# Expert biases folded the other way round, routing slots summed by TensorE a step later, pads issued in pairs, last result parts halved

## The chip, the cores and the metric

One core of one Trainium2 chip (trn2) runs the whole program as one launch. The metric is device microseconds (us); lower is better.

## The reference, cut to what matters

X has 32 sequences of 256 tokens of 128 channels (8192 tokens). Four layers are added to it in turn, each on a layer norm of X: attention; a feed-forward layer whose expert is chosen per sequence; a linear recurrence with a gate; and a routed layer with 8 experts, two of them for each token. The change touches the last, and one bias of the second.

```
    x = x + _L0_attn_ref(_layernorm(x, axis=-1), L0_attn_qkv_w, L0_attn_qkv_b, L0_attn_proj_w, L0_attn_proj_b)
...
        reasoned = jnp.einsum('bsf,bfh->bsh', h, w2) + b2[sel][:, None, :]
        out = reasoned @ Wo + bo
        return hidden_states + 0.3 * out
...
        logits = _ln(xf, router_ln_scale, router_ln_bias) @ router_w.T + router_b
        probs = jax.nn.softmax(logits, axis=-1)
        topw, topi = jax.lax.top_k(probs, K)
        topw = topw / jnp.sum(topw, axis=-1, keepdims=True)
...
        def expert(ls, lb, W1, B1, W2, B2):
            h = jax.nn.gelu(_ln(xf, ls, lb) @ W1.T + B1, approximate=False)
            return h @ W2.T + B2
        ys = jax.vmap(expert)(expert_ln_scale, expert_ln_bias, w1, b1, w2, b2)
        out = jnp.einsum('te,etd->td', gates, ys)
```

## The kernel before, in words

Attention comes first and isn't touched. Then `mixers_and_experts` does the other three layers. Its engines are written out by hand, one block each, and meet at semaphores; an engine waits in its own order.

**Setup and fold.** Routing and expert tables are prepared. `fold(e)` (TensorE L1870-1897, VectorE L1625-1642) turns expert e's raw W1 and W2 and takes the expert's norm scale and bias into W1 and B1: B1_e += W1_e.T bias_e, by 4 products of 128x1, each with a block of W1T as the stationary side. Three experts are folded per step in steps 0 and 1, two in step 2.

**Steps.** 16 groups of 512 tokens (4 tiles of 128) go through a pipeline of steps k. In step k TensorE turns the normed rows of group k-1 (feed-forward), k-3 (recurrence) and k-5 (router), computes the feed-forward of k-1 (`first_product`, `second_product`), the logits of k-5 (`router`) and the values and gates of k-3 (`values_gates`). ScalarE does GELUs, gates and the scaling of norms. VectorE adds residuals, takes norm statistics (`norm_stats`, `rsqrts`), scans the recurrence (`scan`, L1457), picks the two best experts (`best_two(k-5)`) and turns ranks into slots (`places(k-6)`). GpSimd scatters each token's row twice into `sorted_rows` in HBM, at those slots.

A slot is the expert's running count (SX), plus the same-column tokens before in this group, plus a rank inside the tile. TensorE's `ranks(g)` (L1862-1868) makes ranks and tile totals by two bf16 products in the middle of `values_gates`; `places` (L1516-1541) copies the totals, scans them with the running count, and adds, multiplies and reduces to slots. `second_product` adds the bias row b2 per tile by a one-row product (L1828) behind each tile's two products (L1826).

**Planning.** At the groups in LEVELS the running counts are kept (HD). Lists of 256-row tiles are made of them: list A (16 tiles, of groups up to 10) and list B (the other 55). `ER * CAP` rows leave room so that each expert's rows end in a pad of empty rows.

**Slots.** 71 tiles go through a second pipeline, slot s: `expert_turn(s)`, `expert_first(s-1)`, `expert_second(s-2)`. The last groups' routing is done in between: `ranks` in slots 0, 2 and 4. SyncE (SP) loads each tile's rows and its expert's weights into a ring of 5 (`load`, L1073 and L1074, each behind two values read from lists); behind loads 8 to 15 it also writes the pad of one expert (L1111). Load 16 waits for all pads. GpSimd scatters results to `results`. When enough tiles are done, parts of `results` (PARTS_BACK) are read, added to X (L1729, L1731) and stored; the last two parts, of 8 and 4 tiles, wait for all 71 tiles and are loaded half by SP and half by ScalarE's queue (L1353).

## Time and profile before

| | |
|---|---|
| median of 3 runs | 1040.19 us (1039.39 to 1040.78) |
| the profiled execution | 1039.36 us, its span 1037.6 us |
| TensorE busy | 925.7 us (89%) |
| VectorE busy | 725.1 us (70%) |
| ScalarE busy | 654.9 us (63%) |
| GpSimd busy | 513.8 us (50%) |
| attention | to 463 us |
| setup and fold, pipeline filling | 463 to 547 us |
| steps in regular rhythm | 547 to 686 us |
| last steps, first slots | 686 to 745 us |
| slots of tiles | 745 to 1018 us |
| last results back, added, stored | 1018 to 1037.6 us |

Times in the text are from the span's start. PE is TensorE's matmul side, PEld its weight loads, DVE VectorE, ACT ScalarE, POOL GpSimd, SP SyncE with its DMA queue. The profiler's matmul rows overlap a little, so that a price is read from one start to the next. A float32 product appears as two matmul records.

### The profile page before, as it was taken

To read this page: it belongs to the slowest core of one execution; us is meant where nothing else is said; L and a number is where in the kernel's file an instruction comes from. 1 tells how busy PE (TensorE), PEld (TensorE's weight loads), DVE (VectorE), ACT (ScalarE), POOL (GpSimd) and SP (SyncE) were. 2 spreads that over 40 slices of the span, in tenths; PEclk is the share of its full clock that TensorE was granted. 3 is DMA by queue.
4 is the path that set the end of the run, shared out by engine and by line. 5 is a ranking of instruction groups with operands and counts; after the bars stand their busy time and mean duration, and the time that the engine had idled before them with its cause. 6 is when DMAs were issued, how large, how long until landed. Compare 5 with 4: busy or idle time off the path is not lost.

```text
span 1037.6 us, 24800 instructions
## 1 busy us (share of the span) xinstructions
PE 925.7 (89%) x7911; PEld 654.4 (63%) x7911; DVE 725.1 (70%) x2128; ACT 654.9 (63%) x1433; POOL 513.8 (50%) x808
## 2 busy tenths in 40 slices
PE   2699999999999999978899888896798999999992
PEld 0244444444444444447777777774688999999991
DVE  6789888888898888625479888988853333343444
ACT  2178888888888888863578788784443444444440
POOL 5566666666665553000003665554677555555552
PEclk9889999999999999996999999987899999999997
DMA  7322223322222322006111222211455544566875
GB/s 206 95 64 65 68 66 89 84 70 71 64 66 65 106 66 64 3 4 212 52 42 63 83 80 68 70 60 32 138 168 180 168 152 154 172 212 203 275 231 167
DMA packets 91244, 111.51 MB, mean 107 GB/s; under 512 B 13524, under 2 KB 68426, under 8 KB 91120
## 3 DMA queue, kind: packets, MB, share of 16 engines
q1 hardware_dynamic: 81760, 91.82, 29.4%
q0 software_dynamic: 8640, 16.93, 4.9%
q8 instruction: 68, 1.11, 0.5%
q10 hardware_dynamic: 720, 1.18, 0.4%
q14 instruction: 56, 0.46, 0.2%
HBM read 29.65 MB, written 23.09 MB: 51 GB/s over the span
## 4 chain that ended last, share of the span: by engine, by line
PE 31%; DVE 17%; issue 3%; SPq 2%; DMA 2%; ACT 1%; POOL 0%; DVEq 0%; POOLq 0%; ACTq 0%
PE mix_bpt L1977 10%; PE mix_bph L1967 5%; PE mix_bpvg L1967 5%; DVE mix_stat L1402 2%; DVE mix_ST L1457 2%; PE mix_bpt L1959 1%; PE mix_bpo L1826 1%; PE mix_bpvg L1845 1%; PE mix_bpvg L1846 1%; PE mix_bph L1813 1%; DVE X L1474 1%; PE mix_bpm L1896 1%; PE mix_bpo L1828 1%; DVE mix_MM L1470 1%; DVE X L1463 1%
## 5 line engine op out<-in xcount | busy, mean ns | idle before, releaser
L599 DVE TENSOR_REDUCE attn_NM<-attn_smax 128x2 f32<-128x512 f32 x512 | 325.6, 683 | 45.5 <-PE attn_smax L729 43.2
L524 ACT ACTIVATE attn_PR<-attn_score 128x512 f32<-128x512 f32 x512 | 278.3, 599 | 58.9 <-PE attn_score L745 55.9
L1173 POOL DMA_INDIRECT sorted_rows<-mix_ZX,mix_SI x128 | 126.3, 987 | 177.2 <-issue 125.0
L1181 POOL DMA_INDIRECT results<-mix_YS,mix_IT x142 | 141.4, 996 | 112.2 <-DVE mix_IT L1712 73.3
L729 PE MATMUL attn_smax<-attn_KP,attn_QP 64*128 64x256 bf16 x1024 | 170.9, 279 | 16.5 <-DMA attn_KP<-attn_edge 13.9
L745 PE MATMUL attn_score<-attn_QP,attn_KP 64*128 64x256 bf16 x1024 | 165.4, 273 | 11.6 <-DVE attn_NM L599 8.8
L1326 ACT ACTIVATE mix_W<-mix_bph,L 128x256 f32<-128x256 f32 x142 | 59.9, 473 | 146.0 <-PE mix_bph L1967 146.0
L745 PEld LDWEIGHTS attn_score<-attn_QP,attn_KP 64*128 64x128 bf16 x1024 | 70.8, 94 | 114.8 <-ACT attn_PR L524 81.3
L1977 PEld LDWEIGHTS mix_bpt<-attn_W2T,mix_W 128*128 128x128 f32 x1136 | 137.8, 192 | 4.5 <-issue 0.9
L777 PE MATMUL attn_pv<-attn_PR,attn_V 128*32 128x256 f32 x2048 | 136.8, 385 | 2.6 <-ACT attn_PVS L532 2.0
L1977 PE MATMUL mix_bpt<-attn_W2T,mix_W 128*128 x1136 | 138.5, 275 | 0.8 <-DVE mix_YB L1719 0.8
L1719 DVE TENSOR_TENSOR mix_YB<-mix_bpt,L 128x256 f32<-128x256 f32 x71 | 30.1, 424 | 152.8 <-PE mix_bpt L1977 152.6
L729 PEld LDWEIGHTS attn_smax<-attn_KP,attn_QP 64*128 64x128 bf16 x1024 | 70.1, 95 | 32.2 <-issue 15.8
L777 PEld LDWEIGHTS attn_pv<-attn_PR,attn_V 128*32 128x32 f32 x2048 | 54.0, 109 | 51.6 <-issue 23.7
L1967 PE MATMUL mix_bph<-mix_GXT,L 128*128 128x256 f32 x284 | 74.4, 385 | 1.3 <-ACT mix_W L1326 1.3
L1967 PE MATMUL mix_bpvg<-mix_GXT,L 128*128 128x256 f32 x284 | 73.5, 382 | 0.0
L1326 ACT ACTIVATE mix_W<-mix_bpvg,L 128x256 f32<-128x256 f32 x142 | 64.2, 473 | 0.0
L1967 PEld LDWEIGHTS mix_bpvg<-mix_GXT,L 128*128 128x128 f32 x284 | 54.5, 192 | 7.6
L1845 PE MATMUL mix_bpvg<-mix_WM,mix_YT 128*128 128x256 f32 x128 | 45.2, 438 | 10.4 <-DVE mix_ST L1457 10.3
L1967 PEld LDWEIGHTS mix_bph<-mix_GXT,L 128*128 128x128 f32 x284 | 48.9, 192 | 5.4 <-issue 1.5
L435 POOL CAST attn_S<-attn_F 128x512 bf16<-128x512 f32 x31 | 18.9, 609 | 66.5 <-ACT attn_F L494 66.5
L416 POOL TENSOR_SCALAR attn_XN<-X,attn_mv,attn_ny 128x128 f32<-128x128 f32 x60 | 47.0, 795 | 1.6
(316 smaller groups left out, 1583.3 us busy)
## 6 DMA issues: line engine op xcount, KB each, us to landing
L<-attn_WX SPq DMA_DIRECT2D x71, 322.0 KB, 2.9
attn_QP<-attn_S SPq DMA_DIRECT2D x96, 128.0 KB
attn_KP<-attn_S SPq DMA_DIRECT2D x93, 128.0 KB
W2raw<-sorted_rows SPq DMA_DIRECT2D x71, 130.0 KB, 2.1
mix_W<-L SPq DMA_DIRECT2D x32, 257.0 KB
attn_w_raw<-results SPq DMA_DIRECT2D x13, 512.0 KB, 4.8
attn_w_raw<-in_L_ffn_w SPq DMA_DIRECT2D x16, 256.0 KB, 6.0
out<-X SPq DMA_DIRECT2D x7, 512.0 KB, 4.0
```

Of the source, the lines that this page charges most:

```text
L416: nc.gpsimd.tensor_scalar(XN[:, t, :], X[:, g * TPG + t, :], mv[:, t, 0:1], ny[:, NEWTON, t:t + 1], ALU.subtract, ALU.mult).then_inc(xn_do ...
L524: nc.scalar.activation(PR[:, n % PRB, :], SC[n % SCB][:, :], ACT.Exp).then_inc(exp_out, 1)
L599: nc.vector.tensor_reduce(NM[:, k % NMB, :, h ^ 1], PM[n % SCB][:, :].rearrange("p (t m) -> p t m", t=TPB), AX.X, ALU.max, negate=True).th ...
L729: return nc.tensor.matmul(PM[(g * UNITS + w) % SCB][:, t * SEQ:(t + 1) * SEQ], QP[at:at + HALF, g % BUFS, j, tile_cols(b * TPB + t)], KP[a ...
L745: return nc.tensor.matmul(SC[(g * UNITS + u) % SCB][:, m * SEQ:(m + 1) * SEQ], KP[at:at + HALF, g % BUFS, j, tile_cols(b * TPB + m)], QP[a ...
L777: mm = nc.tensor.matmul(PV[c * VW:(c + 1) * VW, x * SEQ:(x + 1) * SEQ], V[:, g % 2, b * TPB + m, h, :], PR[:, (done + h % OCT) % PRB, m * ...
L1173: nc.gpsimd.indirect_dma_start(out=sorted_rows, out_offset=bass.IndirectOffsetOnAxis(ap=SI[:, g % ZBUFS, n, i:i + 1], axis=0), in_=ZX[:, g ...
L1181: nc.gpsimd.indirect_dma_start(out=results, out_offset=bass.IndirectOffsetOnAxis(ap=IT[:, j % OUTS, n:n + 1], axis=0), in_=YS[:, j % OUTS, ...
L1326: nc.scalar.activation(HG[:, j % 2, n, :], XH[n], ACT.Gelu, bias=We[:, j % TURN, H + n:H + n + 1])\
L1845: nc.tensor.matmul(out, YT[:, tile_cols(n)], WM[:, 0, :, :].rearrange("p a c -> p (a c)"), start=True, stop=False)
L1967: nc.tensor.matmul(XH[n], We[:, j % TURN, n * P:(n + 1) * P], GT_[:, j % 2, :], start=True, stop=True)\
L1977: mm = nc.tensor.matmul(XY[:, i * P:(i + 1) * P], HG[:, j % 2, n, i * P:(i + 1) * P], W2T[:, bass.ds(e, 1), n * P:(n + 1) * P].rearrange(" ...
```

## The change

LEVELS gets a level at group 1, so that there are 5 (list A has 4 segments, list B 6). In the experts' fold, the bias product has the bias as its stationary side: `lbias` holds, for expert e, 8 columns that are zero but for column e, and one product of 8x512 per expert adds up all experts in one bank; VectorE adds B1 to it, and in step 3 (BIAS_STEP) four small turns bring the sum into place. SP issues the raw weights of experts 3 to 7 in two lots, behind the small transfer of b2o and that of the chosen experts. `second_product` starts with one bias product over 512 columns. `ranks` is ten products that also add earlier tiles' totals and the running count (`head`), and runs behind the router's turn in the next step; `places` is four operations and stands behind the third norm's statistics. The column of result places is made by GpSimd's iota, not by a copy on VectorE. Two pads are written behind each of loads 8 to 11. The last parts are (8,4), (0,4), (4,4).

The levels, and the parts read back:

```
-LEVELS = (2, 6, 10, 13)
-PLAN_A = LEVELS[2]
+LEVELS = (1, 2, 6, 10, 13)
...
-                  for first, n in ((56, 8), (48, 8), (40, 8), (32, 8), (28, 4), (20, 8), (12, 8), (4, 8), (0, 4))]
+                  for first, n in ((56, 8), (48, 8), (40, 8), (32, 8), (28, 4), (20, 8), (12, 8), (8, 4), (0, 4), (4, 4))]
```

SP's raw weights:

```
+            for e in range(3):
+                raw(e)
             sp.wait_ge(b2_set, 2)
             sp.dma_start(b2o_rows, b2o[:, :]).then_inc(b2_out, 16)
+            for e in range(3, 6):
+                raw(e)
             sp.wait_ge(chosen, 1)
             sp.dma_start(sel[:, :], index[:, 0:1]).then_inc(sel_in, 16)
+            for e in range(6, ER):
+                raw(e)
```

SP's pads:

```
-                e = j - (EARLY - ER)
-                if e >= 0:
-                    sp.wait_ge(planned, ROWS_B)
-                    sp.wait_ge(pad_set, 2)
-                    row = sp.value_load(headi[0:1, e:e + 1], min_val=0, max_val=ER * CAP - E_SLOTS)
-                    sp.dma_start(sorted_rows[bass.ds(row, E_SLOTS), :].rearrange("(n p) c -> p n c", p=P), empty[:, :, :])\
-                        .then_inc(pads_in, 16)
+                for e in range(2 * (j - ER), 2 * (j - ER) + 2):
+                    if 0 <= e < ER:
+                        sp.wait_ge(planned, ROWS_B)
+                        sp.wait_ge(pad_set, 2)
+                        row = sp.value_load(headi[0:1, e:e + 1], min_val=0, max_val=ER * CAP - E_SLOTS)
```

VectorE's `places`:

```
-                nc.vector.tensor_copy(D1[:, :, 0], SX[:, :, TPG]).then_inc(run_in, 1)
                 dve.wait_ge(ranks_full, g + 1)
-                link(nc.vector.tensor_copy(D1[:, :, 1:], PM[:, 96:96 + TPG * ER].rearrange("p (t e) -> p e t", t=TPG)))
-                dve.wait_ge(run_in, g + 1)
-                link(nc.vector.tensor_tensor_scan(SX[:, :, :].rearrange("p e t -> p (e t)"),
-                                                  keep[:, :, :].rearrange("p e t -> p (e t)"),
-                                                  D1[:, :, :].rearrange("p e t -> p (e t)"), 0.0, ALU.mult, ALU.add))
-                link(nc.vector.tensor_tensor(SL[:, :, :], PM[:, 64:64 + TPG * ER].rearrange("p (t e) -> p t e", t=TPG),
-                                             SX[:, :, 0:TPG].rearrange("p e t -> p t e"), ALU.add))
-                link(nc.vector.tensor_tensor(EQ2[:, :, :, :], M[:, :, :, :],
-                                             SL[:, :, :].unsqueeze(1).to_broadcast([P, TOP, TPG, ER]), ALU.mult))
+                link(nc.vector.tensor_copy(head[:, 0, :], PM[0:1, 96:96 + ER]))
+                link(nc.vector.tensor_tensor(EQ2[:, :, :, :], M[:, :, :, :], PM[:, 64:64 + TPG * ER].rearrange(
+                    "p (t e) -> p t e", t=TPG).unsqueeze(1).to_broadcast([P, TOP, TPG, ER]), ALU.mult))
                 link(nc.vector.tensor_reduce(slot[:, :, :], EQ2[:, :, :, :], AX.X, ALU.add))
+                if g >= ZBUFS:
+                    dve.wait_ge(scattered[g % ZBUFS], scattered_by(g - ZBUFS))
                 link(nc.vector.tensor_copy(SI[:, g % ZBUFS, :, :], slot[:, :, :]))
```

VectorE's steps:

```
-                if valid(k - 6):
-                    places(k - 6)
                 if valid(k - 2):
                     norm_stats(1, k - 2)
                 if valid(k - 4):
                     rwkv_residual(k - 4)
                     norm_stats(2, k - 4)
+                if valid(k - 6):
+                    places(k - 6)
```

TensorE's `second_product`:

```
+                nc.tensor.matmul(PO[:, :].rearrange("p (b t c) -> p b t c", b=BPG, t=TPB), ones[0:1, :],
+                                 BR[0:1, g % 2, :, :].unsqueeze(2).to_broadcast([1, BPG, TPB, C]), start=True, stop=False)
                 for n in range(TPG):
                     b, i = divmod(n, TPB)
                     pe.wait_ge(g_out, (g * BPG + b + 1) * FT)
                     for f in range(FT):
-                        nc.tensor.matmul(PO[:, tile_cols(n)], G[:, b, f, i * P:(i + 1) * P],
-                                              W0[:, g % 2, b, F + f * C:F + (f + 1) * C], start=(f == 0), stop=False)
-                    mm = nc.tensor.matmul(PO[:, tile_cols(n)], ones[0:1, :], BR[0:1, g % 2, b, :], start=False, stop=True)
+                        mm = nc.tensor.matmul(PO[:, tile_cols(n)], G[:, b, f, i * P:(i + 1) * P],
+                                              W0[:, g % 2, b, F + f * C:F + (f + 1) * C], start=False, stop=(n == TPG - 1 and f == FT - 1))
                 mm.then_inc(o_full, 1)
```

TensorE's `ranks`:

```
-                m12 = M12[:, :, :].rearrange("p t e -> p (t e)")
-                nc.tensor.matmul(PM[:, 64:64 + TPG * ER], trib[:, :], m12, start=True, stop=True)
-                nc.tensor.matmul(PM[:, 96:96 + TPG * ER], onesb[:, :], m12, start=True, stop=True).then_inc(ranks_full, 1)
+
+                for t in range(TPG):
+                    out = PM[:, 64 + t * ER:64 + TPG * ER]
+                    rhs = M12[:, 0:TPG - t, :].rearrange("p t e -> p (t e)")
+                    nc.tensor.matmul(out, (onesb if t > 0 else trib)[:, :], rhs, start=(t == 0), stop=False)
+                nc.tensor.matmul(PM[:, 64:64 + TPG * ER].rearrange("p (t e) -> p t e", t=TPG), ones[0:1, :],
+                                 head[:, :, :].to_broadcast([1, TPG, ER]), start=False, stop=True)
+                for t in range(TPG):
+                    nc.tensor.matmul(PM[:, 96:96 + ER], onesb[:, :], M12[:, t, :], start=(t == 0), stop=False)
+                nc.tensor.matmul(PM[:, 96:96 + ER], ones[0:1, :], head[:, 0, :], start=False, stop=True).then_inc(ranks_full, 1)
```

TensorE's fold:

```
+                nc.tensor.matmul(PT1[0:ER, :], lbias[:, e, :], W1T[:, e, :], start=(e == 0), stop=(e == ER - 1))\
+                    .then_inc(bias_full, 1)
+
+            def fold_bias():
+                pe.wait_ge(l_out, 3)
                 for n in range(HBLOCKS):
-                    at = 256 + e * HBLOCKS + n
-                    mm = nc.tensor.matmul(PM[:, at:at + 1], W1T[:, e, tile_cols(n)], lcol[:, 1, e:e + 1], start=True, stop=True)
-                mm.then_inc(bias_full, 1)
```

TensorE, one step in regular rhythm before (PM is the bank of routing values, M the two choices, trib and onesb constants):

```order
L1846 MATMUL mix_bpvg<-mix_WM,mix_ST 128x256
L1867 MATMUL mix_bpm<-mix_M,mix_trib 128x32
L1868 MATMUL mix_bpm<-mix_M,mix_onesb 128x32
L1845 MATMUL mix_bpvg<-mix_WM,mix_YT 128x256
...
L1803 MATMUL mix_bpo<-ident,mix_ZX 128x128 x4
L1813 MATMUL mix_bph<-mix_HT,mix_W 128x256 x4
L1858 MATMUL mix_bpm<-mix_rwS,mix_ZT 128x8 x4
L1826 MATMUL mix_bpo<-mix_W,mix_G 128x128 x2
L1828 MATMUL mix_bpo<-mix_BR,mix_ones 128x128
```

and now:

```order
L1877 MATMUL mix_bpm<-mix_M,mix_onesb 128x16
L1877 MATMUL mix_bpm<-mix_M,mix_onesb 128x8
L1878 MATMUL mix_bpm<-mix_head,mix_ones 128x32
L1881 MATMUL mix_bpm<-mix_M,mix_onesb 128x8 x4
L1882 MATMUL mix_bpm<-mix_head,mix_ones 128x8
L1820 MATMUL mix_bph<-mix_HT,mix_W 128x256 x4
L1865 MATMUL mix_bpm<-mix_rwS,mix_ZT 128x8 x4
L1830 MATMUL mix_bpo<-mix_BR,mix_ones 128x512
L1836 MATMUL mix_bpo<-mix_W,mix_G 128x128 x8
L1854 MATMUL mix_bpvg<-mix_WM,mix_YT 128x256
```

The ranks have moved from between the values' products to ahead of the first product, and the eight products of the second product now stand together.

VectorE, the stretch with the slots before:

```order
L1463 TENSOR_TENSOR X<-mix_bpo,X 128x512
L1525 COPY mix_D<-mix_SX 128x8
L1527 COPY mix_D<-mix_bpm 128x8x4
L1529 SCALAR_TENSOR_TENSOR mix_SX<-mix_keep,mix_D 128x40
L1532 TENSOR_TENSOR mix_SL<-mix_bpm,mix_SX 128x32
L1534 TENSOR_TENSOR mix_EQ<-mix_M,mix_SL 128x64
L1536 TENSOR_REDUCE mix_slot<-mix_EQ 128x8
L1537 CAST mix_SI<-mix_slot 128x8
```

and now:

```order
L1472 TENSOR_TENSOR X<-mix_bpo,X 128x512
L1411 BN_STATS mix_stat<-X 128x6 x4
L1479 SCALAR_TENSOR_TENSOR mix_MM<-mix_TH,mix_bpvg 128x256 x2
L1483 TENSOR_TENSOR X<-mix_MM,X 128x512
L1411 BN_STATS mix_stat<-X 128x6 x4
L1531 COPY mix_head<-mix_bpm 1x8
L1532 TENSOR_TENSOR mix_EQ<-mix_M,mix_bpm 128x64
L1534 TENSOR_REDUCE mix_slot<-mix_EQ 128x8
L1537 CAST mix_SI<-mix_slot 128x8
```

Four operations are gone, one small copy is new, and the rest stands behind the recurrence's residual.

SP, behind load 8 now (before, one pad stood between two loads):

```order
L1080 DMA L<-attn_WX 128x644
L1116 TENSOR_LOAD mix_headi
L1116 ISA x2
L1117 ISA
L1117 DMA sorted_rows<-mix_empty 128x2x130
L1116 TENSOR_LOAD mix_headi
L1116 ISA x2
L1117 ISA
L1117 DMA sorted_rows<-mix_empty 128x2x130
L167 TENSOR_LOAD tile_expert
```

Two pads come one behind the other, so loads 9 to 12 each have two ahead of them, and loads 13 to 16 none.

## Rows read from the trace of the kernel before

**Rows 1.** VectorE in the chain of waits: start, us, what; first and last regular step
```profile
547.08 1.18 DVE mix_ST L1457 x2
...
686.33 1.18 DVE mix_ST L1457 x2
```

**Rows 2.** Timeline of VectorE: start, us, engine, line, operation, out<-in, count [idle before]
```profile
608.59 0.18 DVE L1525 COPY mix_D<-mix_SX 128x8 f32<-128x8 f32 x1
...
609.17 0.21 DVE L1532 TENSOR_TENSOR mix_SL<-mix_bpm,mix_SX 128x32 f32<-128x32 f32 x1
609.41 0.23 DVE L1534 TENSOR_TENSOR mix_EQ<-mix_M,mix_SL 128x64 f32<-128x64 f32 x1
...
692.79 0.16 DVE L1540 COPY mix_HD<-mix_SX 1x8 f32<-1x8 f32 x1
```

**Rows 3.** Timeline of TensorE, one regular step
```profile
604.18 0.70 PE L1845 MATMUL mix_bpvg<-mix_WM,mix_YT 128*128 128x256 f32 x2 [0.84 <-DVE mix_ST L1457]
...
606.97 0.19 PE L1867 MATMUL mix_bpm<-mix_M,mix_trib 128*128 128x32 bf16 x1 [0.79 <-DVE mix_M L1507]
607.01 0.18 PE L1868 MATMUL mix_bpm<-mix_M,mix_onesb 128*128 128x32 bf16 x1
...
612.91 0.68 PE L1826 MATMUL mix_bpo<-mix_W,mix_G 128*128 128x128 f32 x4
613.53 0.48 PE L1828 MATMUL mix_bpo<-mix_BR,mix_ones 1*128 1x128 f32 x2
613.94 0.71 PE L1826 MATMUL mix_bpo<-mix_W,mix_G 128*128 128x128 f32 x4
```

**Rows 4.** Busy time by stretch: from:to, length, PE, PEld, DVE, ACT, POOL, clock, DMA share, GB/s
```profile
600.00:640.00 40.00, 34.93 (x201) 28.68 (x200) 35.82 (x166) 31.67 (x84) 22.90 (x23) 1.00 0.24 81
```

**Rows 5.** Timelines of TensorE, VectorE and ScalarE while the pipeline fills
```profile
499.31 1.05 PE L1896 MATMUL mix_bpm<-mix_lcol,attn_WX 128*128 128x1 f32 x8 [0.34 <-DVE attn_WX L1634]
...
523.47 1.26 DVE L1457 TENSOR_TENSOR_SCAN mix_ST<-mix_decb,mix_YT 128x256 f32<-128x256 f32 x2
...
526.11 0.70 PE L1845 MATMUL mix_bpvg<-mix_WM,mix_YT 128*128 128x256 f32 x2
...
541.13 0.38 ACT L1240 ACTIVATE mix_TH<-mix_bpvg 128x256 f32<-128x256 f32 x1 [0.29 <-PE mix_bpvg L1846]
```

**Rows 6.** Timelines of TensorE and ScalarE, step 17 and slot 0
```profile
712.66 1.09 PE L1803 MATMUL mix_bpo<-ident,mix_ZX 128*128 128x128 f32 x4 [4.73 <-DVE X L1463]
...
743.03 1.65 ACT L1246 ACTIVATE mix_ZX<-X,mix_nb,mix_rs 128x128 f32<-128x128 f32 x4 [6.98 <-DVE mix_nb L1448]
```

**Rows 7.** Timeline of SP: from a load to the next without a pad, then with one
```profile
738.50 0.52 SPq L1074 DMA_DIRECT2D L<-attn_WX  x1
...
740.41 0.35 SPq L1073 DMA_DIRECT2D W2raw<-sorted_rows  x1
...
773.86 0.53 SPq L1074 DMA_DIRECT2D L<-attn_WX  x1
...
777.29 0.33 SPq L1073 DMA_DIRECT2D W2raw<-sorted_rows  x1
```

**Rows 8.** DMA issues of the page: count, KB each, median us to landing
```profile
L<-attn_WX SPq DMA_DIRECT2D x71, 322.0 KB, 2.9
```

**Rows 9.** TensorE: turns of tiles 15 and 16 (timeline), a second product (chain of waits)
```profile
799.45 0.44 PE L1959 MATMUL mix_bpt<-ident,W2raw 128*128 128x128 f32 x2 [2.08 <-DMA L<-attn_WX]
...
805.18 0.44 PE L1959 MATMUL mix_bpt<-ident,W2raw 128*128 128x128 f32 x2 [1.78 <-DMA L<-attn_WX]
...
807.35 1.78 PE mix_bpt L1977 x16
```

**Rows 10.** Timeline of the end: last scatter, first and last add of the last parts
```profile
1021.70 0.98 POOL L1181 DMA_INDIRECT results<-mix_YS,mix_IT  x1 [0.30 <-issue]
...
1030.58 1.23 DVE L1729 TENSOR_TENSOR X<-X,attn_w_raw 128x1024 f32<-128x1024 f32 x1 [8.78 <-DMA attn_w_raw<-results]
...
1033.70 0.69 DVE L1731 TENSOR_TENSOR X<-X,attn_w_raw 128x512 f32<-128x512 f32 x1
```

More of the change, by code:

```diff
@@ L937, in mixers_and_experts @@
         behind, lean = sb("behind", [P, TPG]), sb("lean", [P, TPG])
-        keep = sb("keep", [P, ER, TPG + 1])
-        D1, SX = sb("D1", [P, ER, TPG + 1]), sb("SX", [P, ER, TPG + 1])
-        SL, slot = sb("SL", [P, TPG, ER]), sb("slot", [P, TOP, TPG])
+        slot, head = sb("slot", [P, TOP, TPG]), sb("head", [1, 1, ER])
         SI = sb("SI", [P, ZBUFS, TOP, TPG], U32)
@@ L1038, in _, with raw @@
                 sp.dma_start(dst, src).then_inc(routed.rows_in, 16)
-            for e in range(ER):
+            def raw(e):
                 sp.dma_start(routed.w1[:, e, :, :], t["L1_ffn_w1"][e].rearrange("(n p) d -> p n d", p=P))\
@@ L1127, in _ @@
                 store(c)
-            for c in (7, 8):
+            for c in (7, 8, 9):
                 load_results(c, (0,))
-            for c in (7, 8):
+            for c in (7, 8, 9):
                 store(c)
@@ L1166, in scatter @@
                 if 0 in some:
+                    if g >= ZBUFS:
+                        pool.wait_ge(scattered[g % ZBUFS], scattered_by(g - ZBUFS))
+                    else:
+                        pool.wait_ge(wo_full, E * FT // TPG)
+                    nc.gpsimd.iota(ZX[:, g % ZBUFS, :, :, C].bitcast(I32), pattern=[[TOKENS, TOP], [1, TPG]], base=g * TPG,
+                                   channel_multiplier=TILES).then_inc(goals_in, 1)
                     pool.wait_ge(placed, (g + 1) * N_PLACE)
@@ L1345, in _ @@
                     shares(g)
-            for i in range(OUTS):
-                act.wait_ge(returned[i], SUB * 16 * ((NT - 1 - i) // OUTS + 1))
-            for c in (7, 8):
-                first, n, _ = PARTS_BACK[c]
+            for c in (7, 8, 9):
+                first, n, needs = PARTS_BACK[c]
+                for i in range(OUTS):
+                    act.wait_ge(returned[i], SUB * 16 * ((needs - 1 - i) // OUTS + 1))
                 act.wait_ge(added, TOP * (c - len(Y) + 1))
@@ L1661, in _ @@
                     norm_stats(0, k)
+                if k == BIAS_STEP:
+                    fold_bias()
                 if valid(k - 2):
                     ffn_residual(k - 2)
-                if valid(k - 6):
-                    places(k - 6)
                 if valid(k - 2):
@@ L1670, in _ @@
                     norm_stats(2, k - 4)
+                if valid(k - 6):
+                    places(k - 6)
                 if norms(k) and k > 0:
@@ L1685, in _ @@
                 scan(k - 3)
-                places(k - 6)
                 if valid(k - 2):
@@ L1690, in _ @@
                 norm_stats(2, k - 4)
+                places(k - 6)
                 if k == PLAN_A + 8:
@@ L1758, in _ @@
                     add_results(ADD_AT.index(s))
-            for c in (7, 8):
+            for c in (7, 8, 9):
                 add_results(c)
@@ L1849, in values_gates @@
                         mm.then_inc(vg_full, 1)
-                    if n == 1 and valid(g - 2) and with_ranks:
-                        ranks(g - 2)
             def router(g):
@@ L1874, in fold @@
                     for n in range(2):
-                        nc.tensor.transpose(PM[:, COLS + n * ER:COLS + (n + 1) * ER], routed.norm_rows[:, n, :],
-                                            ident[0:ER, 0:ER])
-                    for n in range(HBLOCKS):
-                        mm = nc.tensor.transpose(PM[:, COLS + (2 + n) * ER:COLS + (3 + n) * ER],
-                                                 routed.bias_rows[:, n * P:(n + 1) * P], ident[0:ER, 0:ER])
+                        mm = nc.tensor.transpose(PM[:, COLS + n * ER:COLS + (n + 1) * ER], routed.norm_rows[:, n, :],
+                                                 ident[0:ER, 0:ER])
                     mm.then_inc(l_full, 1)
@@ L1928, in _ @@
                     route_turn(k - 5)
+                if valid(k - 6):
+                    ranks(k - 6)
                 if valid(k - 1):
@@ L1946, in _ @@
                     turn_lists(0, EARLY, PT0)
-                    ranks(k - 6)
-                values_gates(k - 3, False)
+                ranks(k - 6)
+                values_gates(k - 3)
                 router(k - 5)
```

59 lines of the change are left out of this document (32 added, 27 removed).

## The prediction

> **What bounds the kernel.** I read the chain of waits first, then busy time by stretch, then each engine's timeline. The program has stages with different limits, and an edit is worth what it takes off the engine that ends last in its stage.
>
> In the regular steps that is VectorE. In the chain the scan L1457 comes at 547.08 and, ten steps on, at 686.33 [rows 1]: 13.93 us a step. VectorE has no gap in the timeline there. TensorE has two, of 0.84 and 0.79 us, both ended by VectorE [rows 3]; the granted clock is 1.00, the upper level (2.4 GHz) [rows 4]. From 745 us on TensorE is the limit, but for two waits on loads [rows 9]. While the pipeline fills (490 to 541) it is TensorE too, and at the end the results' way through HBM.
>
> **1. The regular steps.** Between 608.59 (L1525) and 609.41 (L1534) two copies, a scan and an add take 0.82 us [rows 2]; all go. A copy of 1x8 comes, priced like that of the running count, 0.16 us busy and 0.20 with its gap [rows 2]. The copy of result places overlaps the statistics behind it and is worth about 0.1, an estimate by the smallest copy here, L1540's 0.16 [rows 2], less that overlap; it goes to GpSimd. So 0.82 - 0.20 + 0.08 = 0.70 a step; ten steps give 7.0, and the new level at group 1 adds one copy of the count (0.2): **-6.8**. Bounds: the product M x slots now reads its second operand from PSUM. L1532, which reads PSUM, has 0.21, L1534, which does not and is twice as long, 0.23 [rows 2], so I price PSUM at nothing; the far ends are 0.5 and 0.8 a step.
>
> VectorE: DVE Perf Modes of the Trainium skill, section on the TRN2 errata, counts 120 cycles of fixed cost for a source in PSUM and 58 for one in SBUF. By it the product would take 62 cycles of 0.96 GHz more, an estimate of 0.065 us, and the sum be 0.65 us smaller over ten steps. L1532 and L1534 show no such difference, so I stay with the rows.
>
> Can TensorE follow? Its work is 13.85 less 0.84 less 0.79, 12.2 us. The second product: a tile's four records and its bias row take 613.94 - 612.91 = 1.03 us [rows 3], four tiles 4.1. Sixteen like records without a bias row between them take 1.78 [rows 9]; the one bias product over 512 columns streams at the rate of those of 256 columns, 0.86, and I add 0.4 for changing between one-row and full weights once, which is what a bias row costs beyond its streaming. That makes 3.0: 1.1 to 1.2 less. The ranks: eight bf16 products at 0.04 [rows 3] and two one-row float32 products at about 0.35 (0.41 for a bias row, 613.53 to 613.94, less columns): 1.0, between 0.6 and 1.6. TensorE gets to 12.0. One new wait: the router now needs `places`' second operation, which stands behind the residual. By the timeline VectorE reaches it some 8.2 us behind the scan, and TensorE the router at about the same time, a stall under 0.4. TensorE stays 0.8 us ahead of 13.2. Covers for what is moved at no price: GpSimd, which takes the iota, is busy 22.90 of 40 us [rows 4].
>
> **2. Fold and filling.** A bias product over 512 columns takes 0.86 in place of 1.05 [rows 5]: 0.2 for each of six experts; the two that run at the lower clock level I cost at nothing, since columns cost double there. Four small turns of the bias rows leave the front (an estimate of 0.25, at the pitch of small turns), and step 3 pays about 0.6, an estimate from one scaling and one sum on VectorE, for waiting on the biases. The second products of steps 1 and 2 give 1.2 each, and 0.2 of a wait for GELUs is filled. Steps 0 to 2 sum to 0.45 + 1.8 + 1.8. In step 3 the gain is capped: the values' products start at 526.11, the scan they need ends at 523.47 + 1.26 = 524.7 [rows 5], and the later VectorE start takes half of that: 0.6. In step 4 ScalarE waits only 0.29 for TensorE [rows 5]: 0.25. **-4.9**, between 1.5 (another engine holds each step) and 7. The new order of raw weights I cost at nothing: no wait for them ends in the chain, before or behind.
>
> **3. Last steps and slot 0.** Step 16: `places` 0.62 and the copy 0.08; VectorE then waits for the gates, which the shorter second product brings 0.8 earlier (an estimate, of its 1.2): -1.5. Step 17: the router's turn waits 4.73 for the residual L1463 [rows 6], which now stands ahead of `places` (-1.5), but the ranks (1.0, at the lower clock 1.5) come behind it on TensorE: -0.3. Step 18 is held by the values' products: -0.2 for copies. Slot 0: ScalarE waits 6.98 for the norms behind `places` [rows 6]: -0.6. **-2.6**, 1 to 4.
>
> **4. Slots 2 and 4.** TensorE has no gap here, so ten products in place of two cost 1.0 - 0.08 twice: **+1.9**, 1.0 to 3.0.
>
> **5. Pads.** From the weights' issue to the next rows' issue takes 1.91 us without a pad and 3.43 with one [rows 7]: a pad is 1.5. Before, a tile costs SP 3.43 and its own weights' issue, 4.0 or more, and TensorE 3.7 (1.78 for the second product [rows 9] and as much for the first), so that SP falls behind; tiles 15 and 16 wait 2.08 and 1.78 [rows 9], and tile 16 turns at 805.18. Now loads 9 to 12 cost 5.6 each. With 2.9 us from issue to landing [rows 8], load 10 lands 0.6 late, 11 and 12 each 1.8 further, 13 and later in time: 4.2 in place of 4.5. The loss moves forward and hardly shrinks: **-0.3**, from -2.5 (the slow landing of load 15 was contention with pads) to +3 (two pads ahead slow a load's landing).
>
> **6. The end.** From the last scatter's issue at 1021.70 to the first add at 1030.58 pass 8.9 us, some 5 of them the load of 1.5 MB, issued once the scatter has landed; the last add ends at 1033.70 + 0.69 [rows 10], after 3.8 us of adds. Now (8,4) needs 70 tiles and its 0.5 MB goes under the last scatter; 1 MB is left, in pieces of 0.25, with the first of them landing 3.5 to 4 us behind issue, and adds of 4 x 0.69 = 2.8. **-2.5**, between 1 and 3.5.
>
> Sum: -6.8 - 4.9 - 2.6 + 1.9 - 0.3 - 2.5 = -15.2. The profiled execution took 1039.36 us, its span 1037.6; so 1024.2 by it. The median lies 0.83 above it: **1025.0** against 1040.19.
>
> **Rivals.**
> (a) The filling is held elsewhere. ScalarE and VectorE form a loop there (gate, residual, norms, scaling) of 11.0 us against 11.3 that a step takes. For: 0.29 us of wait only in step 4. Against: steps 1 and 2 have gaps of microseconds on both. Then 3.4 of the 4.9 are lost: 1028.4.
> (b) Pads starve the loads: load 9 to 12 late by 7 rather than 4.2 us, +3 to +4: 1028.5. For: SP is already the slower side. Against: landings behind a pad took 2.9 us, as those without.
> (c) TensorE takes over the step: if the two one-row products cost 1 us each rather than 0.35, the step is 13.3 and more, stages 1 and 3 lose 5 and slots 2 and 4 add 2.5: 1032.5. Against: the bias rows' 0.41.
> (d) The part (8,4) doesn't get ahead: SP stores parts 5 and 6 first, and if that takes it beyond the last scatter's landing, all 1.5 MB go together again: +2: 1027.
> (e) Slower: the clock. TensorE runs at its lower level (1.2 GHz) in parts of the filling, behind gaps and short work. The change takes columns out of each step and leaves a gap before the values' products. If the lower level came to the regular steps, 12 us of TensorE work would pass 13.2 as soon as some 2.4 us a step ran slow. To eat the 15.2 us it would have to make each of ten steps 1.5 longer than now foreseen, so some 5 us of each slow: about 1042. Against: the two gaps shrink from 1.6 us together to about 1.2, beside 1.00 in the stretch [rows 4].
>
> TensorE: Matmul & The Clock Gate of the Trainium skill, section on HAM oscillation, says that idle gaps in the matmul stream bring the array back to half clock. It speaks against this change, since it shortens TensorE's work in a step held by VectorE; by that rule (e) is the result. The trace bears it out only in the filling and at the last steps, where gaps are longer than a microsecond.
>
> **How the numbers follow.** Forecast 0.42, (a) 0.18, (b) 0.14, (c) 0.10, (d) 0.12, (e) 0.04. The range goes down to 1019 (the terms' good ends, seldom together) and up to 1034 to take in (a) to (d) and two of them at once. A measurement of this kernel can tell 0.2% (2.1 us) from no change. All but (e) are beyond it: faster 0.93, same 0.04, slower 0.03.
>
> **What would show it.** Scans 13.2 us apart; `places` 0.9 us from its first start to its last; no gap before the ranks; eight second products together in about 1.8 us; tiles 10 to 12 waiting for loads and 15 and 16 not; the last load's wait under 4.5 us. I am wrong if the steps stay at 13.9, if TensorE's router or ranks wait longer than 0.5 in each step, or if the granted clock falls below 0.95 between 547 and 680.

## The result, and the profile after

| | before | changed |
|---|---|---|
| median of four runs, us | 1040.49 | 1025.64 |
| lowest and highest | 1039.39, 1040.83 | 1022.21, 1026.65 |
| profiled execution, its span | 1039.36, 1037.6 | 1026.65, 1024.9 |

The ratio is 0.9847 (95%: 0.9821 to 0.9874). The changed kernel's runs scatter over 4.4 us and the profiled one is the slowest, so the two profiles differ by 12.7 us where the medians differ by 14.9. The same kernel timed once more gave 1023.49 (1021.96 to 1026.61), ratio 0.9844 (0.9821 to 0.9866).

Five marks split a span: the first turn of the eight experts' raw weights for the mixers' tables (464.01 before, 465.68 now), the scans of steps 5, 15 and 18, and the turns of the first and the last of the 71 tiles. Each column is read from timelines; "predicted" has the prediction's terms.

| stretch, us | before | changed | difference | predicted |
|---|---|---|---|---|
| start to first mark | 464.0 | 465.7 | +1.7 | 0 |
| filling, to the scan of step 5 | 83.0 | 75.9 | -7.05 | -4.9 |
| ten regular steps | 139.2 | 130.9 | -8.35 | -6.8 |
| scan of step 15 to first tile | 47.85 | 48.3 | +0.5 | -2.6 |
| first to last tile's turn | 273.7 | 275.6 | +1.9 | +1.9 and -0.3 |
| last tile's turn to the end | 29.8 | 28.5 | -1.3 | -2.5 |

The first row is nothing of the change: over the thirteen profiles of this study the first mark lies between 463.3 and 466.8.

A regular step, first on VectorE (timeline; start, duration, engine, line, operation):

```profile
607.28 1.26 DVE L1466 TENSOR_TENSOR_SCAN mix_ST<-mix_decb,mix_YT 128x256 f32<-128x256 f32 x2
...
615.22 0.87 DVE L1411 BATCH_NORM_STATS2 mix_stat<-X 128x6 f32<-128x128 f32 x4
616.01 0.14 DVE L1531 COPY mix_head<-mix_bpm 1x8 f32<-1x8 f32 x1
616.18 0.22 DVE L1532 TENSOR_TENSOR mix_EQ<-mix_M,mix_bpm 128x64 f32<-128x64 f32 x1
616.44 0.22 DVE L1534 TENSOR_REDUCE mix_slot<-mix_EQ 128x8 f32<-128x64 f32 x1
616.69 0.17 DVE L1537 CAST mix_SI<-mix_slot 128x8 uint32<-128x8 f32 x1
616.90 0.18 DVE L1430 TENSOR_TENSOR mix_dm<-mix_stat 128x12 f32<-128x12 f32 x1
...
620.28 1.27 DVE L1466 TENSOR_TENSOR_SCAN mix_ST<-mix_decb,mix_YT 128x256 f32<-128x256 f32 x2
```

The scans are 13.00 us apart here, and 13.1 to 13.3 in four of the ten steps; before, they were 13.83 to 14.05. `places` takes 0.89 from its first start to the next operation's (1.54 before, 608.59 to 610.13). L1532 now reads PSUM, is 64 wide and takes 0.22; L1534, as wide and with both sources in SBUF, took 0.23 [rows 2]. So the cost of a PSUM source that the Trainium skill's "VectorE: DVE Perf Modes" counts (section on the TRN2 errata) doesn't show here. There is one more gain: the first operation that reads the last statistics started 1.00 us behind their start before (timeline of VectorE), and `places`, which doesn't read them, starts 0.79 behind.

```profile
612.42 0.87 DVE L1402 BATCH_NORM_STATS2 mix_stat<-X 128x6 f32<-128x128 f32 x4
613.42 0.18 DVE L1421 TENSOR_TENSOR mix_dm<-mix_stat 128x12 f32<-128x12 f32 x1
```

TensorE in a step (timeline, [idle before <- who ended it]):

```profile
608.60 0.70 PE L1854 MATMUL mix_bpvg<-mix_WM,mix_YT 128*128 128x256 f32 x2 [1.00 <-DVE mix_ST L1466]
...
613.51 0.18 PE L1877 MATMUL mix_bpm<-mix_M,mix_trib 128*128 128x32 bf16 x1
...
613.69 0.40 PE L1878 MATMUL mix_bpm<-mix_head,mix_ones 1*128 1x32 f32 x2
...
614.21 0.38 PE L1882 MATMUL mix_bpm<-mix_head,mix_ones 1*128 1x8 f32 x2
614.52 1.99 PE L1820 MATMUL mix_bph<-mix_HT,mix_W 128*128 128x256 f32 x8
616.55 1.03 PE L1865 MATMUL mix_bpm<-mix_rwS,mix_ZT 128*128 128x8 f32 x8
617.51 1.12 PE L1830 MATMUL mix_bpo<-mix_BR,mix_ones 1*128 1x512 f32 x2
618.56 2.05 PE L1836 MATMUL mix_bpo<-mix_W,mix_G 128*128 128x128 f32 x16
```

One gap of 1.00 is left, ahead of the values; the ranks cost 1.01 (613.51 to 614.52), and neither they nor the router wait. The work is 13.0 - 1.0 = 12.0 us.

At the end (timelines of the last results' scatter, of the loads behind it, and of VectorE):

```profile
1010.30 0.98 POOL L1190 DMA_INDIRECT results<-mix_YS,mix_IT  x1 [0.31 <-issue]
1010.87 0.36 ACTq L1362 DMA_DIRECT2D attn_w_raw<-results  x1
1015.42 0.33 ACTq L1362 DMA_DIRECT2D attn_w_raw<-results  x1
1015.69 0.69 DVE L1736 TENSOR_TENSOR X<-X,attn_w_raw 128x512 f32<-128x512 f32 x1 [5.29 <-DMA attn_w_raw<-results]
...
1021.50 0.69 DVE L1738 TENSOR_TENSOR X<-X,attn_w_raw 128x512 f32<-128x512 f32 x1
```

The part (8,4) does get ahead (issue 1010.87). But the loads that need the last scatter are issued 5.1 us behind it (1010.30 to 1015.42), and were 3.8 behind before (the scatter at 1021.70 [rows 10], the loads at 1025.51, timeline of SP):

```profile
1025.51 1.35 SPq L1086 DMA_DIRECT2D attn_w_raw<-results  x2
```

### The profile page after: what moved, and what is told of

It reads as the page before. It is cut to its first block, busy times and chain, and to the rows that moved or that the text cites. A ratio compares the mean times of both kernels' runs of the same rounds, so it can differ in the third digit from the quotient of the medians.

```text
span 1024.9 us, 24788 instructions
## 1 busy us (share of the span) xinstructions
PE 920.1 (90%) x7927; PEld 644.6 (63%) x7927; DVE 716.1 (70%) x2068; ACT 656.4 (64%) x1433; POOL 517.2 (50%) x822
## 4 chain that ended last, share of the span: by engine, by line
PE 30%; DVE 18%; issue 3%; DMA 2%; ACT 1%; SPq 1%; POOL 0%; POOLq 0%; DVEq 0%; ACTq 0%
PE mix_bpt L1997 12%; PE mix_bph L1987 6%; PE mix_bpvg L1987 6%; DVE mix_stat L1411 3%; DVE mix_ST L1466 2%; PE mix_bpt L1979 1%; PE mix_bpvg L1854 1%; DVE X L1483 1%; PE mix_bpvg L1855 1%; DVE mix_MM L1479 1%; PE mix_bpt L1905 1%; DVE X L1472 1%; DVE mix_M L1510 1%; DVE mix_EQ L1507 1%; DVE mix_EQ L1508 1%
## 5 line engine op out<-in xcount | busy, mean ns | idle before, releaser
L1997 PEld LDWEIGHTS mix_bpt<-attn_W2T,mix_W 128*128 128x128 f32 x1136 | 139.0, 193 | 4.6 <-issue 0.9
L1987 PE MATMUL mix_bpvg<-mix_GXT,L 128*128 128x256 f32 x284 | 74.4, 385 | 0.0
```

What stands on the lines that cost most here:

```text
L1987: nc.tensor.matmul(XH[n], We[:, j % TURN, n * P:(n + 1) * P], GT_[:, j % 2, :], start=True, stop=True)\
L1997: mm = nc.tensor.matmul(XY[:, i * P:(i + 1) * P], HG[:, j % 2, n, i * P:(i + 1) * P], W2T[:, bass.ds(e, 1), n * P:(n + 1) * P].rearrange(" ...
```

## The experiments

Each starts from the changed kernel unless it says otherwise. A ratio is to the kernel before, run beside it; 0.001 is 1.04 us.

**u_ranks: ranks and places as before.**

```
-                for t in range(TPG):
-                    out = PM[:, 64 + t * ER:64 + TPG * ER]
-                    rhs = M12[:, 0:TPG - t, :].rearrange("p t e -> p (t e)")
-                    nc.tensor.matmul(out, (onesb if t > 0 else trib)[:, :], rhs, start=(t == 0), stop=False)
...
+                nc.tensor.matmul(PM[:, 64:64 + TPG * ER], trib[:, :], m12, start=True, stop=True)
+                nc.tensor.matmul(PM[:, 96:96 + TPG * ER], onesb[:, :], m12, start=True, stop=True)
```

> The changed kernel with the ranks and places computed as before (two products on TensorE in the middle of the values' products, the running count by a scan on VectorE, places behind the residual); the result-place indices stay with GpSimd. Theory A, VectorE alone sets the regular step: scans come 13.75 us apart instead of 13.0, ten steps give +7.5, slots 2 and 4 give back 1.8, steps 16 to 18 about nothing: 1031 us against 1025.6 of the changed kernel. Theory B, part of the regular gain belongs to the shorter second product on TensorE: scans 13.3 apart, +3 - 1.8: 1027. Theory A also says that the values' products wait about 1.8 us a step for the scan, in one or two gaps.

1032.73 us, ratio 0.9921 (0.9907 to 0.9936). The ten steps take 139.0 instead of 130.9, and TensorE waits 2.07 and 0.80 in a step (timeline, the first of the two):

```profile
598.92 0.70 PE L1865 MATMUL mix_bpvg<-mix_WM,mix_YT 128*128 128x256 f32 x2 [2.07 <-DVE mix_ST L1470]
```

The slots give back what they should: the third tile comes 5.82 behind the second (6.67 in the changed kernel), the fifth 3.87 behind the fourth (4.85). So the whole regular gain is VectorE's, theory A; and at 13.8 to 14.2 a step it is larger than the 13.75 expected.

**u_biasrow: a bias row behind each tile.**

```
-                nc.tensor.matmul(PO[:, :].rearrange("p (b t c) -> p b t c", b=BPG, t=TPB), ones[0:1, :],
...
+                    mm = nc.tensor.matmul(PO[:, tile_cols(n)], ones[0:1, :], BR[0:1, g % 2, b, :], start=False, stop=True)
```

> The changed kernel with one bias row behind each tile of the second product, as before. TensorE's regular step grows by 1.1 us, from 12.0 to 13.1, where VectorE's is 13.0. Theory A, TensorE has just enough reserve: scans stay within 13.0 to 13.2 us, the wait of the values' products for the scan (1.0 us) is gone, the filling loses 1.2 in each of steps 1 and 2 and some in 3 and 4: +3 to +4, 1029. Theory B, TensorE becomes the limit and drags the chain scan, values, gate, residual: scans 13.5 or more apart, 1032 or above. Theory C, the filling was not shortened by the bias row but by the clock (10 us less at the lower level in that one profile): +1 or less.

1031.16 us, ratio 0.9914 (0.9901 to 0.9928). The filling takes 79.1 (75.9 in the changed kernel). Both have the same spell, a stretch at the lower clock level, ahead of the fold and none in it, so 3.2 of the filling's gain are the second product's. The steps are those of the changed kernel, but for one of 14.93, and this one is most of what the time lies above the 1029 expected. In it the clock was lower for a while (windows, columns as in rows 4):

```profile
620.00:648.00 28.00, 27.81 (x175) 23.13 (x173) 25.27 (x117) 24.22 (x64) 16.87 (x19) 1.00 0.23 78
648.00:660.00 12.00, 12.00 (x56) 9.68 (x54) 9.38 (x41) 7.64 (x20) 7.53 (x9) 0.72 0.26 89
```

TensorE has no gap any more. The changed kernel's spells in the regular steps are shorter and cost nothing: the step in which one falls takes 13.00, as its neighbours do, and the step of 13.33 takes as long in the control, where it has none. A spell about as long as this one is on record with the single bias product too: in fold_widened below (granted clock 0.54 from 581 to 588.5) it made a step of 14.10. Theory A holds, with nothing to spare: the one bias product isn't needed for 13.0, and of a long spell it pays about 0.8 of 1.9 us.

**u_fold: the bias fold as before, with the new order of raw weights.**

```
-                nc.tensor.matmul(PT1[0:ER, :], lbias[:, e, :], W1T[:, e, :], start=(e == 0), stop=(e == ER - 1))\
+                for n in range(HBLOCKS):
+                    mm = nc.tensor.matmul(PM[:, at:at + 1], W1T[:, e, tile_cols(n)], lcol[:, 1, e:e + 1], start=True, stop=True)
```

> The changed kernel with the experts' bias folded as before (four one-column products for each expert, no bias sum in step 3); the order of the raw weights stays new. Theory A (the prediction's terms): six experts get 0.2 slower, four small turns come back to the front (0.25), the wait of 0.6 in step 3 goes: +0.9, 1026.5. Theory B: the new bias product took 0.95 us beside 1.05 of the old one, so the six give 0.6, and the wait gained back is as large: no change within 0.5 us. Either way the filling's 7.05 us (first scan of the regular steps against the first set-up product) is then mostly the second product's and the clock's.

1032.22 us, ratio 0.9926 (0.9908 to 0.9944): 6.6 slower, and both theories wrong. The filling takes 86.6. Its timeline on TensorE:

```profile
478.37 1.08 PE L1901 MATMUL mix_bpm<-mix_lcol,attn_WX 128*128 128x1 f32 x8 [0.35 <-DVE attn_WX L1632]
...
481.19 1.87 PE L1901 MATMUL mix_bpm<-mix_lcol,attn_WX 128*128 128x1 f32 x8
...
488.29 3.78 PE L1811 MATMUL mix_bph<-mix_HT,mix_W 128*128 128x256 f32 x8 [0.68 <-ACT mix_HT L1229]
```

The first group of one-column products takes 1.08, the second 1.87, and the first product that follows them 3.78 in place of 1.99: the array has gone to 1.2 GHz. Windows of 10 us, of this kernel (columns as in rows 4, the clock third from the end):

```profile
476.00:486.00 10.00, 9.16 (x52) 8.27 (x52) 4.23 (x14) 3.52 (x8) 0.00 (x0) 0.66 0.68 225
486.00:496.00 10.00, 9.32 (x27) 6.24 (x27) 2.53 (x16) 5.31 (x13) 0.00 (x0) 0.50 0.14 53
496.00:506.00 10.00, 9.65 (x57) 8.76 (x56) 4.54 (x11) 1.77 (x4) 0.00 (x0) 0.67 0.15 54
506.00:516.00 10.00, 9.32 (x27) 6.24 (x27) 3.54 (x21) 5.73 (x15) 0.00 (x0) 0.50 0.00 0
```

of the kernel before:

```profile
476.00:486.00 10.00, 8.41 (x59) 7.58 (x59) 3.43 (x15) 3.90 (x8) 0.00 (x0) 0.84 0.63 190
486.00:496.00 10.00, 9.33 (x38) 7.37 (x37) 4.28 (x22) 4.06 (x10) 0.00 (x0) 0.61 0.27 105
```

and of the changed one:

```profile
476.00:486.00 10.00, 8.41 (x49) 5.90 (x49) 4.51 (x22) 4.50 (x9) 0.15 (x1) 0.90 0.85 274
486.00:496.00 10.00, 8.63 (x47) 5.29 (x45) 5.49 (x24) 6.47 (x15) 0.00 (x0) 1.00 0.21 79
```

From 476.5 to 541 us the granted clock is 0.74 here and 0.89 in the kernel before, which has the same one-column products. New theory: the old fold's one-column products bring the lower level. Rivals: its gaps do, or the spells fall at random.

**u_end: the levels and last parts as before.**

```
-LEVELS = (1, 2, 6, 10, 13)
+LEVELS = (2, 6, 10, 13)
...
-                  for first, n in ((56, 8), (48, 8), (40, 8), (32, 8), (28, 4), (20, 8), (12, 8), (8, 4), (0, 4), (4, 4))]
+                  for first, n in ((56, 8), (48, 8), (40, 8), (32, 8), (28, 4), (20, 8), (12, 8), (4, 8), (0, 4))]
```

> The changed kernel with the old levels and the old two last parts of results. Theory A: the end is worth what the two profiles show, 1.3 us between the last tile's turn and the end, less one copy of 0.2 us: +1.1, 1026.7; the last scatter then lands 3.8 us after its issue instead of 5.1, because no load of results runs under it, and the 1.5 MB behind it take the 1.3 us again and more. Theory B, the prediction's size: +2.5, 1028.1, and the later landing of the last scatter is chance.

1023.84 us, ratio 0.9847 (0.9832 to 0.9862): not to be told from the changed kernel. In the profile the last scatter's loads are issued 3.75 behind it again (1005.60 to 1009.35), and from the last tile's turn to the end pass 29.7, against 28.5 and 28.2 in the changed kernel's two profiles. The stretch bears out theory A's 1.3; the whole doesn't show it.

**after_again: the control.**

> The changed kernel itself once more, as a control for the runs beside it and to see what scatters. Its four runs so far lie between 1022.2 and 1026.7 us; expected 1024 to 1026. Theory A (the fold's one-column products bring TensorE's lower clock level, the wide bias product does not): no stretch at the lower level between the first fold product and the first scan. Theory B (the spells of the lower level fall at random): one of some 7 to 10 us may well be there, and the filling then takes 80 us instead of 76.

1023.49. The filling takes 74.4, with no spell in the fold: so far theory A. What scatters between its profile and the first: spells ahead of the fold and in steps 17 and 18, and one wait for a load at tile 57 (counted from 0; 5.07 instead of 3.73).

**u_pads: one pad a load.**

```
-                for e in range(2 * (j - ER), 2 * (j - ER) + 2):
-                    if 0 <= e < ER:
+                e = j - (EARLY - ER)
+                if e >= 0:
```

> The changed kernel with the pads one by one behind loads 8 to 15, as before. Theory A: a pad costs SyncE the same 1.5 us wherever it stands, tiles 15 and 16 wait some 2 us each in place of tiles 11 and 12, and the time between the first and the last tile's turn is the same within 0.5 us: 1025.6. Theory B: two pads side by side are dearer or cheaper, by 1.5 us or more in that stretch.

1024.49 us, ratio 0.9845 (0.9823 to 0.9867). The wait for a load moves back, as theory A says, though to tile 16 alone, 3.00 us, not to 15 and 16. From the first tile's turn to that of tile 20 pass 87.8, in the changed kernel 88.0 and 86.7. Beside such a scatter a gain from pairs under 1 us can't be seen.

**fold_filled: u_fold with work in the gaps.**

```
+                for n in range(3):
+                    nc.tensor.transpose(PH[0][:, tile_cols(n)], routed.w1[:, e, n, :], ident[:, :])
                 pe.wait_ge(a_out, e + 1)
```

> The kernel with the fold as before (1032.2 us; its profile shows the lower level of TensorE's clock in 34 us of the filling), and into each wait of 0.35 us ahead of the one-column products three turns of 128x128 into a bank nobody reads: work without use. Theory A, the clock falls because the fold is made of gaps and one-column products: with the gaps filled the level stays up wholly or mostly, 1026 to 1029, faster although TensorE does more. Theory B, the old fold is slow for another reason (its longer chain of turn, copy and product): no faster than 1032, rather 0.5 slower.

1029.96 us, ratio 0.9907 (0.9885 to 0.9928). The filling takes 80.0 instead of 86.6, with one spell (granted clock 0.61 from 486 to 496) where u_fold had two long ones. The medians differ by less than the intervals tell apart; the profile says that more work made the fold shorter, but that filling the gaps alone doesn't end the spells.

**fold_widened: u_fold, products 128 columns wide.**

```
-                    mm = nc.tensor.matmul(PM[:, at:at + 1], W1T[:, e, tile_cols(n)], lcol[:, 1, e:e + 1], start=True, stop=True)
+                    mm = nc.tensor.matmul(PM[:, at:at + P], W1T[:, e, tile_cols(n)],
+                                          lcol[:, 1, e:e + 1].to_broadcast([P, P]), start=True, stop=True)
```

> The kernel with the fold as before (1032.2 us), its 32 one-column products (four for each expert) made 128 columns wide: the same weight loads, the same number of products, every product's first column the wanted one and the rest overwritten or never read. A product of one column took 0.23 us, one of 128 columns streams in 0.21, so nothing gets longer. Theory A, the narrow products bring the lower clock level: with wide ones no or hardly any stretch at the lower level in the fold's steps, 1025 to 1027. Theory B, the old fold is slow for its gaps or its order: the stretches at the lower level stay, 1030 to 1033.

1026.01 us, ratio 0.9845 (0.9821 to 0.9868): 6 us faster than u_fold, intervals apart. The filling takes 75.9, just what the changed kernel's takes. Timeline and windows:

```profile
483.46 1.16 PE L1901 MATMUL mix_bpm<-mix_lcol,attn_WX 128*128 128x128 f32 x8 [0.35 <-DVE attn_WX L1632]
...
490.49 1.99 PE L1811 MATMUL mix_bph<-mix_HT,mix_W 128*128 128x256 f32 x8 [0.67 <-ACT mix_HT L1229]
```
```profile
486.00:496.00 10.00, 8.98 (x60) 7.26 (x61) 4.58 (x24) 5.57 (x15) 0.00 (x0) 1.00 0.24 93
496.00:506.00 10.00, 8.29 (x57) 6.83 (x56) 6.97 (x24) 3.75 (x9) 0.00 (x0) 1.00 0.15 54
506.00:516.00 10.00, 8.43 (x60) 6.79 (x59) 4.87 (x19) 7.37 (x18) 0.00 (x0) 1.00 0.14 54
```

The gaps of 0.35 and 0.67 are all there, the weight loads and the count of products are those of u_fold, and the clock stays at 1.00. Theory A: the narrow products were the cause of these spells. Why they brought 34 us at the lower level in u_fold and only 14 in the kernel before, no run shows.

**gap_filled: products without use in step 17's wait.**

```
+                if k == GROUPS + 1:
+                    for n in range(12):
+                        nc.tensor.matmul(PH[0][:, 0:SEQ], ident[:, :], decb[:, :], start=True, stop=True)
                 route_turn(k - 5)
```

> The changed kernel with 12 products of 256 columns without use in step 17, where TensorE waits 5.57 us for the residual ahead of the router's turn. Before this wait the clock is at its upper level, behind it at the lower until 702.9 us. Theory A, the gap brings the lower level: with it filled, the ranks and the values' products of step 17 run at the upper level, from scan 15 to scan 18 pass 36 to 36.5 us instead of 38.6: 1023.5. Theory B, the spell comes anyway (in the kernel before one began at 698.4 amid dense work): no change, or the spell comes a step later: 1025.6 or up to 0.5 more for the filler.

1022.99 us, ratio 0.9826 (0.9806 to 0.9847). The median isn't to be told from the changed kernel's. First the changed kernel (timeline of TensorE, then a window; the values' products take 1.22 and 1.06 where 0.70 and 0.59 are usual):

```profile
695.71 1.09 PE L1810 MATMUL mix_bpo<-ident,mix_ZX 128*128 128x128 f32 x4 [5.57 <-DVE X L1472]
...
698.10 1.22 PE L1854 MATMUL mix_bpvg<-mix_WM,mix_YT 128*128 128x256 f32 x2
```
```profile
692.00:706.00 14.00, 9.62 (x42) 8.15 (x42) 9.47 (x39) 3.71 (x11) 5.12 (x6) 0.63 0.08 26
```

and with the gap filled:

```profile
695.19 0.63 PE L1810 MATMUL mix_bpo<-ident,mix_ZX 128*128 128x128 f32 x4 [0.39 <-DVE X L1472]
...
696.67 0.70 PE L1854 MATMUL mix_bpvg<-mix_WM,mix_YT 128*128 128x256 f32 x2
```
```profile
686.00:704.00 18.00, 15.66 (x89) 13.34 (x87) 15.62 (x73) 8.38 (x22) 8.99 (x11) 1.00 0.11 34
704.00:716.00 12.00, 10.11 (x42) 8.13 (x42) 8.15 (x39) 3.38 (x11) 7.77 (x9) 0.57 0.28 80
716.00:732.00 16.00, 12.42 (x52) 9.80 (x51) 11.94 (x58) 7.53 (x21) 11.00 (x13) 0.57 0.49 164
```

From scan 15 to scan 18 pass 35.2 us, 3.4 less than in the first profile and 2.8 less than in the control. That is theory A for the stretch. But from scan 18 to the first tile it takes 10.6 (9.7, 9.4), and the third tile comes 8.34 behind the second (6.67): at 704 the lower level comes after all, behind the next waits, and 2.5 to 2.9 us are given back. The end is theory B's.

**pads_act: all pads on ScalarE's queue.**

```
+                if 6 <= s < 6 + ER:
+                    e = s - 6
+                    row = act.value_load(headi[0:1, e:e + 1], min_val=0, max_val=ER * CAP - E_SLOTS)
+                    nc.scalar.dma_start(sorted_rows[bass.ds(row, E_SLOTS), :].rearrange("(n p) c -> p n c", p=P), empty[:, :, :])\
+                        .then_inc(pads_in, 16)
```

> The changed kernel with all eight pads taken from SyncE and issued by ScalarE, one in each of slots 6 to 13 behind the GELUs of a tile. Theory A, tiles 11 and 12 wait only because pads take SyncE's time (1.5 us each): no tile waits for a load, the time from the first to the last tile's turn shrinks by 4.5 us to about 271.2, 1019 to 1020. Theory B, the loads are late because transfers of pads and loads share the DMA engines, or ScalarE's GELUs come late behind an issue of 1.5 us: half or more of the 4.5 stay.

1022.37 us, ratio 0.981 (0.9786 to 0.9833), the lowest ratio of the study, though its interval overlaps the changed kernel's. Tiles 1 to 15 no longer wait for a load; first to last tile's turn takes 271.8, where the changed kernel's two profiles have 275.6 and 275.8. That is 3.8 of the 4.5 us, and the time lies above the 1019 to 1020 expected. One wait is left (timeline):

```profile
788.38 1.95 PE L1996 MATMUL mix_bpt<-attn_W2T,mix_W 128*128 x16
791.05 0.44 PE L1978 MATMUL mix_bpt<-ident,W2raw 128*128 128x128 f32 x2 [0.72 <-DMA L<-attn_WX]
```

Load 16 waits for the last pad, which ScalarE issues at 781.84, and goes out at 787.88, one tile late. ScalarE's GELUs stay 3.73 apart. So theory A: SyncE's time was what the pads cost. Two pads in each of slots 6 to 9 would have the last out earlier; no run shows what that gives.

**end_late: the part (8,4) behind all tiles.**

```
+    PARTS_BACK[7] = (8, 4, NT)
```

> The changed kernel with the part (8,4) of the results loaded only after all tiles, so that no load runs under the last scatter. Theory A, the load under the last scatter makes it land 1.3 us later (5.1 after its issue in place of 3.8): it lands at 3.8 again, the three loads of 0.5 MB then go together, and from the last tile's turn to the end pass 28.5 to 29.5 us against 28.2 to 28.5; the time is the same within 1 us. Theory B, the later landing has another cause: it stays at 5.1, and the end grows by 1.5 to 2, 1025.5.

1024.88 us, ratio 0.9833 (0.9808 to 0.9857). The last scatter is issued at 1009.93, the loads behind it at 1013.67: 3.7 us again, so the load under the scatter does delay its landing. From the last tile's turn to the end it takes 28.4, as with the early part. What the early part wins in bytes, it loses in the landing. Against u_end (29.7), which loads the same bytes behind the last scatter, what differs are the smaller pieces and the levels, so that the end's 1.3 us come from the pieces as far as the two runs show; the pieces alone weren't varied.

## Why the prediction was right, and where it was not

The time (1025.0 against 1025.64), the range and the side were right, and so was the account of which engine each stage waits for; what it had of the clock was not. Four terms were mis-sized: the steps and the filling gained 1.6 and 2.2 us more than forecast, the last steps and the end 3.1 and 1.2 less. They nearly cancel, so that the time came so near is in part luck.

**The regular steps** (-6.8, measured -8.35). The mechanism holds: VectorE's step, nothing of TensorE's (u_ranks). The size per step was 0.70 and is 0.83. The operations removed and added give 0.65 (0.62 forecast) and the copy of result places 0.08, as forecast. The term that was missing is the overlap: behind the last statistics `places` also hides 0.21 of the time until these can be read. 0.11 comes back among the small operations behind. TensorE's 12.0 us came out, from a bias product at 1.05 and ranks at 1.0. The router has no wait. Rival (c) had its price wrong, the one-row products cost 0.3 and not 1 us, but TensorE's reserve is as thin as it feared: u_biasrow shows none without the single bias product.

**Fold and filling** (-4.9, measured -7.05). "0.2 for each of six experts" was wrong in kind. It set the duration of the old group, 1.05, against a streaming time, 0.86. From start to start the old group took 0.92 at the upper level (timeline of the kernel before), and the new product takes 0.95 (482.06 to 483.01):

```profile
480.93 1.05 PE L1896 MATMUL mix_bpm<-mix_lcol,attn_WX 128*128 128x1 f32 x8 [0.35 <-DVE attn_WX L1634]
481.85 0.63 PE L1887 MATMUL mix_bpvg<-ident,attn_w_raw 128*128 128x128 f32 x4
```

With the clock level the same, the filling takes as long with the old fold, made wide, as with the new (fold_widened, 75.9 each); the gain of turning it round is that it has no one-column products. The prediction read the 10 us at the lower level in the filling, and held that the change would leave them. It named idle gaps as what brings the level down, as the Trainium skill does ("TensorE: Matmul & The Clock Gate", section on HAM oscillation). In step 17 the trace agrees with that rule: filling the gap of 5.57 kept 1.00. In the fold it doesn't suffice: there the gaps stayed and the level held once the products were wide. The second product's share came out: 3.2 measured, 2.4 and a little in steps 3 and 4 foreseen. The wait for the bias sum in step 3 is there (0.58, 0.6 foreseen).

**Last steps and slot 0** (-2.6, measured +0.5, in the control -0.5). The residual ahead of `places` brings the router's turn 1.5 us earlier, as said. But the values' products behind it take 6.06 (5.41 in the control) instead of 4.51: the lower level that comes in the wait of 5.57 lasts into the sixth of the eight (granted clock 0.63 from 692 to 706), and before it ended in the third. From scan 17 to scan 18, costed at -0.2, pass 1.54 us more than before (0.87 in the control). The step that failed is costing this part at the clock of the trace of before.

**Slots 2 and 4** (+1.9): +0.81 and +0.98, borne out both ways by u_ranks.

**Pads** (-0.3). Tile 11 waits 2.60 for its load:

```profile
773.49 0.44 PE L1979 MATMUL mix_bpt<-ident,W2raw 128*128 128x128 f32 x2 [2.60 <-DMA L<-attn_WX]
...
774.63 1.66 PE L1987 MATMUL mix_bpvg<-mix_GXT,L 128*128 128x256 f32 x4
776.08 3.01 PE L1997 MATMUL mix_bpt<-attn_W2T,mix_W 128*128 x16
778.93 0.38 PE L1979 MATMUL mix_bpt<-ident,W2raw 128*128 128x128 f32 x2
```

The loss moved forward, as said, to tile 11 here and to tiles 11 and 12 in the control (2.40 and 0.68), not 10 to 12. The waits are 2.6 and 3.1 against 3.9 [rows 9], but in the first profile tile 11's own products then run at the lower level (3.01 for 1.95) and take 1.7 back. From tile 9's turn to tile 18's pass 38.2 us before, and 38.4 and 37.2 in the two profiles. With two pads, from the weights' issue to the next rows' issue pass 4.6 to 5.1 us, so the two cost SyncE 2.6 to 3.2 (one 1.5 [rows 7]), about twice one, and rival (b) had nothing.

**The end** (-2.5, measured -1.3). The part gets ahead, so rival (d) is out. The price that was missing is the last scatter's landing, 1.3 us later under that part's load, as end_late shows.

**The slower rival (e)**, a lower clock in the regular steps, didn't come: three short spells in ten steps in place of two (granted clock 0.96 over the ten), and no step longer for them. The gap of 1.00 in each step left the clock up.

What stays open: why the same narrow products brought more of the lower level in u_fold than in the kernel before, why the spells last longer in step 17 in some profiles than in others, and how much of the medians' scatter of 4 us they make.
